# Expert 7 as the last job of a GNN + mixture-of-experts kernel, with its last second-layer half in two column blocks

**Profiler page.** One profiled execution on the slowest core, in us unless ns is written; L12 is line 12 of the kernel. 1 busy time (PEld: TensorE's weight loads), 2 busy tenths in 40 slices (PEclk: granted clock), 3 DMA queues, 4 the chain that ended last, 5 costly groups with the idle time before them and its releaser, 6 DMA issues.

```text
span 715.7 us, 8830 instructions
## 1 busy us (share of the span) xinstructions
PE 476.9 (67%) x3872; PEld 157.4 (22%) x3872; DVE 95.8 (13%) x239; ACT 54.7 (8%) x134; POOL 5.9 (1%) x10
## 2 busy tenths in 40 slices
PE   4999886995665766665656564665765565666755
PEld 2556554231112111211112110211121110211121
DVE  8715605200000000000000000000000000000000
ACT  3123331000000000000000000000000000000000
POOL 2000000000000000000000000000000000000000
PEclk9999996998879768898989989988799879987887
DMA  9999999999999999999999999999999999999994
GB/s 343 424 426 424 427 426 384 390 427 428 429 426 429 429 427 428 429 430 428 428 429 429 428 429 429 429 429 428 429 429 428 429 429 429 428 429 429 429 428 191
DMA packets 21531, 299.03 MB, mean 418 GB/s; under 512 B 2771, under 2 KB 2771, under 8 KB 3076
## 3 DMA queue, kind: packets, MB, share of 16 engines
q1 hardware_dynamic: 21072, 298.59, 98.4%
q10 hardware_dynamic: 406, 0.09, 0.1%
q0 software_dynamic: 32, 0.04, 0.0%
HBM read 298.32 MB, written 0.39 MB: 417 GB/s over the span
## 4 chain that ended last, share of the span: by engine, by line
DMA 73%; PE 24%; DVE 2%; ACT 1%; issue 0%; ACTq 0%; DVEq 0%
DMA ring<-in_w 72%; PE bank L749 11%; PE bank L918 7%; PE bank L885 2%; DMA etw<-in_etw 1%; PE bank L909 1%; PE bank L868 1%; PE bank L761 1%; PE bank L857 0%; PE bank L778 0%; PE bank L752 0%; PE bank L826 0%; PE bank L845 0%; PE bank L893 0%; DVE qk L491 0%
## 5 line engine op out<-in xcount | busy, mean ns | idle before, releaser
L885 PE MATMUL bank<-ring,xT 128*32 128x512 f32 x1024 | 160.7, 762 | 107.8 <-DMA ring<-in_w 107.4
L918 PE MATMUL bank<-ring,qk 128*32 128x512 f32 x1024 | 149.7, 713 | 83.1 <-DMA ring<-in_w 76.3
L885 PEld LDWEIGHTS bank<-ring,xT 128*32 128x32 f32 x1024 | 31.4, 125 | 230.4 <-DMA ring<-in_w 170.0
L918 PEld LDWEIGHTS bank<-ring,qk 128*32 128x32 f32 x1024 | 30.1, 120 | 184.2 <-DMA ring<-in_w 130.8
L711 DVE COPY qk<-bank 128x512 f32<-128x512 f32 x16 | 11.1, 692 | 288.7 <-PE bank L897 288.7
L909 PE MATMUL bank<-x_s,sc 128*96 128x512 f32 x64 | 39.3, 699 | 13.0 <-DVE x_s L722 13.0
L749 PE MATMUL bank<-ring,qk 128*32 128x256 f32 x576 | 44.1, 390 | 3.0 <-ACT qk L374 2.4
L752 PE MATMUL bank<-ring,qk 128*32 128x256 f32 x192 | 44.0, 390 | 0.0
L722 DVE COPY x_s<-bank 128x512 f32<-128x512 f32 x16 | 11.1, 692 | 240.9 <-PE bank L918 240.9
L416 ACT ACTIVATE qk<-bank 128x512 f32<-128x512 f32 x16 | 9.6, 597 | 419.3 <-PE bank L885 419.3
L749 PE MATMUL bank<-ring,xT 128*32 128x256 f32 x432 | 34.2, 398 | 0.0
(11 more groups left out here) (178 smaller groups left out, 170.0 us busy)
## 6 DMA issues: line engine op xcount, KB each, us to landing
ring<-in_w SPq DMA_DIRECT2D x128, 2048.0 KB, 36.3
ring<-in_gnn_w SPq DMA_DIRECT2D x12, 2048.0 KB, 29.7
ring<-in_gnn_w SPq DMA_DIRECT2D x4, 1024.0 KB, 10.3
x_s<-in_x SPq DMA_DIRECT2D x1, 384.0 KB, 4.4
out<-x SPq DMA_DIRECT2D x2, 192.0 KB, 2.1
cols_i<-in_cols POOLq DMA_DIRECT2D x1, 37.1 KB, 7.4
gate_w<-in_gate ACTq DMA_DIRECT2D x1, 32.0 KB, 11.5
ring<-in_rows ACTq DMA_DIRECT2D x1, 24.8 KB
```

What stands on the lines that cost most here:

```text
L885: last = mm(ps_h[SLOTS * j:SLOTS * (j + 1), :], xg[:, k, :], w[:, HALF * j:HALF * (j + 1)], start=(k == 0), stop=(k == W1C - 1))
L918: last = mm(ps_y[d][SLOTS * j:SLOTS * (j + 1), :], h_T[:, P * c + SLOTS * j:P * c + SLOTS * (j + 1)], w[:, j, :], start=(c == 0), stop=(c ...
```

**Starting point.**

| | before |
|---|---|
| median of 3 runs | 716.71 us |
| profiled execution / its span | 717.56 / 715.7 us |
| PE (matmul) busy | 476.9 us, 67% |
| DVE / ACT busy | 95.8 / 54.7 us |
| mean granted TensorE clock | 0.87 of full speed |
| DMA | 299.03 MB, mean 418 GB/s |
| chain that ended last | DMA 73%, PE 24%, DVE 2%, ACT 1% |

**Computes.**

```python
x = x + gnn(layernorm(x), edges)                  # q,k,v, second projections, masked attention, wo
z = layernorm(x)
top_v, top_i = top_k(z @ gate_w.T, 2)
gates = softmax(top_v)                            # combine[n, e]: gate of token n for expert e, else 0
for e in range(8):
    h = relu(z @ w1[e].T)                         # w1[e]: 4096 x 1024
    y = h @ w2[e].T                               # w2[e]: 1024 x 4096
    out = out + combine[:, e, None] * y
x = x + out
```

**Modification.** The last job is always expert 7 (LAST), and overflow jobs come before it; the number of overflow jobs (`over`) sets where its positions and gates lie in `jp` and `jg`. The last job stands outside the loops of the engines. It neither gathers tokens nor copies sc for a next job. The second layer of its last unit is loaded differently: the first column half in four transfers of 1 MB, one for each chunk, and the second half from a tensor of its own, `w2_end`, in which the 512 columns are split in two strips of 256, each with the whole contraction: strip 0 in two transfers of 1 MB, strip 1 in transfers of 1, 0.5 and 0.5 MB. Each strip is copied by ScalarE (`y_s`), scattered, copied out and stored by itself, strip 0 by VectorE and the SyncE queue, strip 1 by ScalarE and its own queue.

```diff
--- before.py
+++ after.py
@@ -42,7 +42,7 @@
 HALF = 512
 SLOTS = 32
 OVER = (2 * N) // (SLOTS + 1)
-JOBS = E + OVER + 1
+JOBS = E + OVER
 UNITS = 2
 UF = F // UNITS
 CT = UF // P // 4
@@ -54,6 +54,9 @@
 SLOTS_ALL = 20
 PER_JOB = UNITS * (W1C + W2C)
 TURN = PER_JOB - SLOTS_ALL
+STRIP = HALF // 2
+PIECES = ((0, 0, 2), (0, 2, 4), (1, 0, 2), (1, 2, 3), (1, 3, 4))
+LAST = E - 1
 EPS = 1e-5
 FAR = -1e30
 SCALE = 1.0 / 8.0
@@ -89,7 +92,7 @@
     return (TURN + r) % SLOTS_ALL
 
 
-def gnn_moe_kernel(nc, x_d, rows_d, cols_d, etw_d, gnn_w_d, colb_d, bo_d, gate_d, w1_d, w2_d, out_d):
+def gnn_moe_kernel(nc, x_d, rows_d, cols_d, etw_d, gnn_w_d, colb_d, bo_d, gate_d, w1_d, w2_d, w2_end_d, out_d):
     with ExitStack() as ctx:
         def sb(name, shape, dt=F32):
             return ctx.enter_context(nc.sbuf_tensor(name, shape, dt))
@@ -188,6 +191,7 @@
         table = sb("table", [1, 1 + OVER], I32)
 
         bank = [ctx.enter_context(nc.psum_tensor(f"bank{b}", [P, HALF], F32)) for b in range(8)]
+        ps_z = bank[6]
         ps_h, ps_t, ps_y, ps_o = bank[0], bank[1], bank[2:4], bank[4:6]
 
         def quarter(b, rows=P, n=4):
@@ -255,7 +259,11 @@
         h_ready, hT_done, hT_ready = sem("h_ready"), sem("hT_done"), sem("hT_ready")
         y_ready = [sem("y_ready0"), sem("y_ready1")]
         scat_done = [sem("scat_done0"), sem("scat_done1")]
-        out_ready = [sem("out_ready0"), sem("out_ready1")]
+        out_ready = sem("out_ready")
+        first_in = [sem(f"first_in{c}") for c in range(CT)]
+        strip_in = [sem(f"strip_in{z}") for z in range(len(PIECES))]
+        strip_done, strip_y, strip_scat = sem("strip_done"), sem("strip_y"), sem("strip_scat")
+        strip_out, last_out = sem("strip_out"), sem("last_out")
         stored = sem("stored")
 
         block = ctx.enter_context(nc.Block())
@@ -283,6 +291,17 @@
                 src = w1_d[expert, u, r // 2] if r < W1C else w2_d[expert, u, (r - W1C) // 2]
                 sp_.dma_start(slot(s, 2), src).then_inc(ring_in[s // 2], 16)
 
+            def last_unit(used, w):
+
+                for i in range(CT):
+                    sp_.wait_ge(chunk_used, used(W1C + i - RING + 1))
+                    sp_.dma_start(slot(ring_slot(W1C + i)), w2_d[LAST, UNITS - 1, i // 2, :, CHUNK * (i % 2):CHUNK * (i % 2 + 1)]).then_inc(
+                        first_in[i], 16)
+                for z, (strip, a, b) in enumerate(PIECES):
+                    sp_.wait_ge(chunk_used, used(W1C + CT + (CT * strip + b - 1) // 2 + 1 - RING))
+                    a, b = (STRIP * 4 * (CT * strip + c) for c in (a, b))
+                    sp_.dma_start(w[:, a:b], w2_end_d[:, a:b]).then_inc(strip_in[z], 16)
+
             for c in range(0, PER_JOB, 2):
                 if c < SLOTS_GNN:
                     sp_.wait_ge(gnn_used, NGC - SLOTS_GNN + c + 2)
@@ -295,22 +314,27 @@
                 before = TURN + c if c < RING else PER_JOB + c - RING
                 sp_.wait_ge(chunk_used, before + 2)
                 expert_pair(1, c, ring_slot(c % RING))
-            with sp_.Fori(2, E) as e:
+            with sp_.Fori(2, LAST) as e:
                 for c in range(0, PER_JOB, 2):
                     sp_.wait_ge(chunk_used, e * PER_JOB + (c - RING + 2))
                     expert_pair(e, c, ring_slot(c % RING))
             sp_.wait_ge(table_ready, 1)
-            jobs = sp_.value_load(table[0:1, 0:1], min_val=E, max_val=E + OVER)
-            with sp_.If(jobs > E):
-                with sp_.Fori(E, jobs) as job:
-                    e = sp_.value_load(table[0:1, bass.ds(job - (E - 1), 1)], min_val=0, max_val=E - 1)
+            over = sp_.value_load(table[0:1, 0:1], min_val=0, max_val=OVER)
+            with sp_.If(over > 0):
+                with sp_.Fori(LAST, over + LAST) as job:
+                    e = sp_.value_load(table[0:1, bass.ds(job - (LAST - 1), 1)], min_val=0, max_val=E - 1)
                     for c in range(0, PER_JOB, 2):
                         sp_.wait_ge(chunk_used, job * PER_JOB + (c - RING + 2))
                         expert_pair(e, c, ring_slot(c % RING))
-            for d in range(2):
-                sp_.wait_ge(out_ready[d], 1)
-                sp_.dma_start(out_d[:, HALF * d:HALF * (d + 1)], out_s[:, HALF * d:HALF * (d + 1)]).then_inc(stored, 16)
-            sp_.wait_ge(stored, 32)
+            for c in range(0, PER_JOB - W2C, 2):
+                sp_.wait_ge(chunk_used, over * PER_JOB + (LAST * PER_JOB + c - RING + 2))
+                expert_pair(LAST, c, ring_slot(c % RING))
+            last_unit(lambda k: over * PER_JOB + (LAST * PER_JOB + RING + k), slot(ring_slot(W1C + CT), CT))
+            sp_.wait_ge(out_ready, 1)
+            sp_.dma_start(out_d[:, 0:HALF], out_s[:, 0:HALF]).then_inc(stored, 16)
+            sp_.wait_ge(strip_out, 1)
+            sp_.dma_start(out_d[:, HALF:HALF + STRIP], out_s[:, HALF:HALF + STRIP]).then_inc(stored, 16)
+            sp_.wait_ge(stored, 48)
 
 
         @block.gpsimd
@@ -408,19 +432,33 @@
             act.wait_ge(gather_done, 1)
             nc.scalar.copy(xg[:, 0:5, :], gathered(6, 5)).then_inc(xg_ready, 1)
             act.wait_ge(table_ready, 1)
-            jobs = act.value_load(table[0:1, 0:1], min_val=E, max_val=E + OVER)
-            with act.Fori(0, jobs) as job:
+            over = act.value_load(table[0:1, 0:1], min_val=0, max_val=OVER)
+            def middle(job, u, end=False):
+
+                n = job * UNITS + u
+                act.wait_ge(chunk_used, n * RING + W1C)
+                nc.scalar.activation(h_s, ps_h[:, :], ACT.Relu).then_inc(h_ready, 1)
+                if u == UNITS - 1 and not end:
+                    act.wait_ge(gather_done, job + 2)
+                    nc.scalar.copy(xg[:, 0:5, :], gathered(6, 5)).then_inc(xg_ready, 1)
+                act.wait_ge(chunk_used, n * RING + W1C + CT)
+                nc.scalar.copy(y_s[:, 0:HALF], ps_y[0][:, :]).then_inc(y_ready[0], 1)
+
+            with act.Fori(0, over + LAST) as job:
                 for u in range(UNITS):
-                    n = job * UNITS + u
-                    act.wait_ge(chunk_used, n * RING + W1C)
-                    nc.scalar.activation(h_s, ps_h[:, :], ACT.Relu).then_inc(h_ready, 1)
-                    if u == UNITS - 1:
-                        act.wait_ge(gather_done, job + 2)
-                        nc.scalar.copy(xg[:, 0:5, :], gathered(6, 5)).then_inc(xg_ready, 1)
-                    act.wait_ge(chunk_used, n * RING + W1C + CT)
-                    nc.scalar.copy(y_s[:, 0:HALF], ps_y[0][:, :]).then_inc(y_ready[0], 1)
-            act.wait_ge(scat_done[0], jobs * UNITS)
-            nc.scalar.copy(out_s[:, 0:HALF], ps_o[0][0:N, :]).then_inc(out_ready[0], 1)
+                    middle(job, u)
+            for u in range(UNITS):
+                middle(over + LAST, u, True)
+            act.wait_ge(scat_done[0], over * UNITS + E * UNITS)
+            nc.scalar.copy(out_s[:, 0:HALF], ps_o[0][0:N, :]).then_inc(out_ready, 1)
+            act.wait_ge(strip_done, 1)
+            nc.scalar.copy(y_s[:, HALF:HALF + STRIP], ps_y[1][:, 0:STRIP]).then_inc(strip_y, 1)
+            act.wait_ge(strip_done, 2)
+            nc.scalar.copy(y_s[:, HALF + STRIP:D], ps_z[:, 0:STRIP]).then_inc(strip_y, 1)
+            act.wait_ge(strip_scat, 2)
+            nc.scalar.copy(out_s[:, HALF + STRIP:D], ps_o[1][0:N, STRIP:HALF]).then_inc(last_out, 1)
+            act.wait_ge(last_out, 1)
+            act.dma_start(out_d[:, HALF + STRIP:D], out_s[:, HALF + STRIP:D]).then_inc(stored, 16)
 
 
         @block.vector
@@ -621,7 +659,7 @@
             dve.wait_ge(chosen_ready, 1)
             step(stt(rank1, bank[2][0:N, 0:E], 1.0, chosen, ALU.add, ALU.mult))
             steps_done()
-            step(ts(jp[:, 0:E], rank1, -1.0, None, ALU.add))
+            step(ts(jp[:, 0:LAST], rank1[:, 0:LAST], -1.0, None, ALU.add))
             steps_done()
 
             def select(job):
@@ -655,9 +693,8 @@
             step(ts(tmp, first, r1[:, 5:6], None, ALU.mult))
             steps_done()
             step(stt(gates, second, r1[:, 6:7], tmp, ALU.mult, ALU.add))
-            step(nc.vector.memset(jg[:, E + OVER:], 0.0))
-            steps_done()
-            step(nc.vector.tensor_copy(jg[:, 0:E], gates))
+            steps_done()
+            step(nc.vector.tensor_copy(jg[:, 0:LAST], gates[:, 0:LAST]))
             steps_done()
             select_gated(0).then_inc(selg_ready, 1)
 
@@ -685,26 +722,27 @@
             step(tt(val, val, own, ALU.mult))
             steps_done()
             step(nc.vector.tensor_reduce(ot[:, 0, :], val, AX.X, ALU.add))
-            step(nc.vector.tensor_reduce(jg[:, E:E + OVER], vg, AX.X, ALU.add))
-            step(nc.vector.memset(jp[:, E + OVER:], -1.0))
+            step(nc.vector.tensor_reduce(jg[:, LAST:LAST + OVER], vg, AX.X, ALU.add))
             step(nc.vector.tensor_copy(ge, iota_f[:, None, 0:E].to_broadcast(wide)))
             step(nc.vector.tensor_reduce(r1[:, 9:10], extra, AX.X, ALU.add))
             steps_done()
```

(83 more changed lines are left out.)

**Forecast.** The prediction took the weight stream to bound the kernel's end: landing 706.65 + matmuls 0.7 + copy 0.36 + scatter 0.65 + output copy 0.36 + gaps 0.2 + store 2.46 = 711.4 us of span; forecast time 712.6 us, range 711.8 to 714.0.

**Outcome.** The kernel needs nearly the same time, 0.37% less.

| | before | after |
|---|---|---|
| median of 7 runs each | 716.71 us (715.64 to 719.12) | 713.72 us (713.30 to 715.30) |
| ratio, 95% interval | | 0.9963 (0.9948 to 0.9977), 2.65 us less (1.6 to 3.7) |
| profiled execution / span | 717.56 / 715.7 us | 713.30 / 711.4 us |
| PE busy, mean granted clock | 476.9 us, 0.87 | 478.8 us, 0.87 |
| from the last landing to the end | 9.05 us | 4.45 us |

What follows compares the result with a forecast made beforehand.

Steps and rivals of the forecast that it cites:

- a shorter tail behind the last landing: Work after the last weights arrive: shrinks so that the span ends at 711.4 us instead of 715.7, saving 4.3 us.
- 0.2 for TensorE being late: At the last piece: 0.2 us taken off the saving, since at the lower clock strips take nearly as long as their transfers.
- the kernel waits for weights to its end: Near the end: 37 us transfers form the chain of waits, with about 2 us of matmuls between them.
- the last landing would hardly move: End of the weight stream: all 299 MB are still read, so the last byte still lands at about 706.65 us.
- the copies and the scatter of the new tail: Behind the last matmuls: ScalarE copy of 256 columns 0.36 us, scatter on half the columns 0.65, output copy 0.36.
- The span of an execution of the change: Whole profiled span: 711.4 us, the landing at 706.65 plus the new tail's terms, instead of 715.7.
- the store: Last step of the span: 2.46 us as before, because its fixed part dominates.
- the 0.7 us for the last matmuls: Behind the last landing: a quarter of the columns, 0.9 us at this stage's clock or 0.48 at full speed; 0.7 taken.
- The way to a slower kernel that the prediction feared: Last 8 MB: smaller transfers stream badly or wait on freed slots, taking a quarter longer, giving 717.5 us; slower had chance 0.02.
- the size of the old tail: Before, behind the last landing: matmuls 3.62 us, copy 0.70, scatter 1.11, gap 0.35, output copy 0.69, store 2.46.
- the small transfers: Last 8 MB in 1 and 0.5 MB transfers: the sum gave them no cost, keeping the landing at 706.65 us.

**Why the prediction was right in its mechanism and too high in its size.**

**Main cause of the gain.** The forecast was 4.1 us less: 4.3 us by a shorter tail behind the last landing, less 0.2 for TensorE being late. The stream of weights ends at nearly the same moment, and less work stands behind its last landing. At full clock that tail is 7.4 us in the kernel before (seen with filler matmuls that held the clock) and 4.45 in the change. Transfers of 1 and 0.5 MB take 0.36 us longer for the last 8 MB (19.92 us on the average of four traces against 19.56 in four with 2 MB transfers). 7.4 - 4.45 - 0.36 = 2.6 us; measured were 2.65 us (1.6 to 3.7) and 2.4 us (1.4 to 3.3) less in two comparisons.

**What was right.** That the kernel waits for weights to its end, that the last landing would hardly move and that only what follows it could be won; and the copies and the scatter of the new tail, each within 0.02 us. The span of an execution of the change was forecast at 711.4 us and found at 711.4, but with luck: the landing came 0.3 us later than taken and the store 0.3 us sooner (2.1 us for half the columns, where 2.46 were kept). Luck too is the 0.7 us for the last matmuls, which took 0.68: it was a middle between 0.48 at full clock and 0.9 at half, and they ran at full clock. With the order changed (expert 7 in the last job, outside the loops) but the old last transfers and widths the kernel took 0.9 us less than before (0.2 to 1.5, where the dropped copy of sc is 0.35), and with the strips in 2 MB transfers 1.3 us less (0.5 to 2.1): 1.98 us of matmuls stood behind the last landing there, 0.68 in the change. The way to a slower kernel that the prediction feared, a quarter slower stream at the end, was 0.36 us in fact.

**The step that failed: the size of the old tail.** The prediction took 3.62 us for the 16 matmuls behind the last landing from the one profiled execution, and so a tail of 9.05 us for all executions. The same trace has 57 such groups in the experts' second layers: 35 took 1.92 to 1.93 us, the rest up to 3.64, and the mean is 2.40. In the last place of a job the six jobs before took 1.92 or 1.93 each; only the last job's took 3.57, and it is the one that counts. It was drawn from the slow end. The prediction priced the new matmuls between the two clocks, 0.7 us, but the old ones at the slow clock alone, so 1.65 us of its 4.3 (3.62 - 1.97) exist only in executions whose last group is slow. Two other traces with the 2 MB ending had 1.93 us (order changed alone, the group 0.2 us late) and, with filler, 1.97. The profiled execution itself, 717.56 us, was 0.85 above the median of its kernel, and 15 of 85 later executions were slower; that of the change, 713.30 us, was 0.42 below its median, and 3 of 19 executions were faster. 4.26 - 0.85 - 0.42 = 3.0 us is the difference of the medians. The gap was in the numbers at hand: a sum that ends in a span of 715.7 was subtracted from 716.71, the median, though the execution of that span took 717.56. The span of 711.4 us plus the 1.9 us by which an execution is longer than its span gives 713.3, and with the 0.2 set aside 713.5; 713.7 was the median.

**A smaller miss: the small transfers.** They were held to be free; they took 0.36 us. The 0.2 us set aside for TensorE being late was of the right kind: in one execution of the change, of 715.73 us, the clock was 0.54 from 701 to 708 us, the chain ran through TensorE for the last 9 us, and its last matmuls ended at 710.13 us. By that trace's last w1 landing plus 19.92 us they would have been due near 709.4, so about 0.7 us were lost.

**What moves the landing itself.** The executions of the kernel before differ by up to 3.6 us on the chips compared, those of the change by 3.2, and not by the tail alone. Around 125 us all slots are full, the stream stands, and TensorE has yet to do the router and the gather. In the seven traces without filler and in that of the kernel before with filler in its last two jobs, the last w1 transfer landed 565.5 to 566.0 us after the first expert began, while that beginning moved from 120.8 to 123.0 us. In a slower execution of the change it was at 122.95 instead of 121.28 us, and that transfer landed 1.7 us later. The gather took 3.73 us in both; 1.3 of the 1.7 us arose at the start, where TensorE came to full clock at 18.0 us instead of 15.2. Filler matmuls in all experts held the clock at the end of the kernel before, yet the median stayed, 716.70 us. In their trace, of the slowest execution, the last landing came 2.8 us later; 1.7 of these were there when the first expert began, ahead of any filler.

**What stays open.** How often the last group of the kernel before runs slow: with filler in the last two jobs only, which held its clock, the time was 0.2 us less (1.0 less to 0.6 more), which neither shows nor excludes the 0.5 us or more that the share in the trace would give. And why the change with that late filler took 715.32 us where the change took 713.93 on the same chip: its tail was 4.5 us and its last 8 MB took 19.97, as they should, but its last w1 transfer landed at 688.9 us in the trace. 1.3 us were lost in the first unit of the last job, where one 2 MB transfer landed 6.18 us behind the one ahead of it instead of 4.89. The change with filler in all experts has such a step too, of 6.35 us, and the kernel before with filler has none; why the transfer came late isn't known. These two fillers therefore can't tell how the two kernels compare at full clock.

**What to carry to other kernels.**

In a kernel that waits for memory to its end, cut the last transfers small and give each a short piece of the output, so that little stands behind the last landing; here 2 MB to 0.5 MB at the end was worth about as much as the narrower copies and the order together (1.4 and 1.3 us, each known to about 1 us). Before a row of a single execution goes into a sum, look at the spread of the same instruction group in the same trace, price old and new at the same clock, and compare the profiled execution's own time with the median. An effect of 2 to 3 us in a kernel whose executions spread over 3.6 needs a measure inside each trace, such as the time between two landings, and the trace of the unaltered kernel in a slower execution beside that of an altered one.

**What the runs showed of the hardware.**

TensorE went between its two clock levels, 1.2 and 2.4 GHz, from group to group in the waits for weights: 16 matmuls took 1.92 us with a granted clock of 1.00 and up to 3.64 with 0.50, and a scatter 1.10 or 2.02. With filler that shortened the idle time before each group from up to 3 us to about 1.25, 116 of 123 groups took under 2 us. The Trainium skill says in TensorE: Matmul & The Clock Gate, under "HAM oscillation — how this bites in real kernels", that waits for transfers between groups of matmuls let the clock fall, so that the next group starts slow. The traces here agree in part: 22 of 57 groups took more than 1.93 us, but a wait of 2.65 us stood before a group of 3.33 us at 696.92 us and also before one of 1.92 at 618.62.

At full clock 8, 16 and 32 matmul instructions of 256 columns took 0.64, 1.07 and 1.93 us as a group, which makes 0.054 us for each and about 0.2 besides, an estimate from these rows. So a quarter of the columns cost more than a quarter of the time, 0.64 us and not 0.48.

A fall of the clock costs nothing while the weights are late, but it did behind the last landing and ahead of the first expert, where the stream comes to wait for TensorE: from the transposes that begin the router to the first expert it took 10.2 us with a gather of 2.27 and 11.8 with one of 3.73. Keeping TensorE busy is no remedy by itself, as the filler showed.
